# The square of the relu: from a VectorE multiplication to a ScalarE activation, in a two-phase transformer block

## The edit

For each of the 64 pairs the square of `rl` is an `ACT.Square` activation on ScalarE, right behind that pair's relu, in place of a `tensor_tensor` multiplication on VectorE. It writes the same tile in place and raises the same semaphore `sq`.

```diff
+                def square(m, pair):                     # on the scalar engine
+                    part = rl[:, 2 * pair:2 * pair + 2, :].rearrange("p k t -> p (k t)")
+                    act.wait_ge(relu, 2 * m + pair + 1)
+                    act.activation(part, part, ACT.Square).then_inc(sq, 1)
...
                     relu_of(0, 0)                        # crossing, scalar engine
+                    square(0, 0)
                     spread_diagonal(n)
                     relu_of(0, 1)
+                    square(0, 1)
                     merge_32(n, par)
...
                     relu_of(1, 0)
+                    square(1, 0)
                     relu_of(1, 1)
+                    square(1, 1)
                     ogt_high(n, 1)
...
                         for pair in range(2):            # ffn_body, scalar engine
                             relu_of(m, pair)
+                            square(m, pair)
...
-                def square(m, pair):                     # on the vector engine
-                    part = rl[:, 2 * pair:2 * pair + 2, :]
-                    dve.wait_ge(relu, 2 * m + pair + 1)
-                    dve.tensor_tensor(out=part, in0=part, in1=part, op=ALU.mult).then_inc(sq, 1)
...
                     ln_var(dve, ln, n + 2)               # crossing, vector engine
-                    square(0, 0)
-                    square(0, 1)
                     weight_low("v", [1, 2, 3])
...
                     apply_next(n + 3)
-                    square(1, 0)
-                    square(1, 1)
                     ogt_low(n, 1)
...
-                        for pair in range(2):            # ffn_body, vector engine
-                            square(m, pair)
                         for pair in range(2):
                             ka_low(m, pair)
```

## The computation

```python
xr = mu_r * x + (1.0 - mu_r) * x_prev        # x is the normed input here
xk = mu_k * x + (1.0 - mu_k) * x_prev        # x_prev: the same, one token back
r = jax.nn.sigmoid(jnp.einsum('btc,dc->btd', xr, W_r))
k = jnp.einsum('btc,dc->btd', xk, W_k)
k_act = jnp.square(jax.nn.relu(k))
out = r * jnp.einsum('btc,dc->btd', k_act, W_v)
...
x = x + gb * out
```

## The kernel as it stood

| what | value |
|---|---|
| time, median of 3 runs | 1912.61 us |
| profiled execution: its own time / its span | 1912.25 / 1910.5 us |
| granted TensorE clock over the span | 0.992 |
| busy: PE / DVE / ACT / POOL | 1855.5 / 1425.6 / 701.0 / 468.7 us |
| busy from 1420 to 1800 us (380 us): PE / DVE / ACT / POOL | 380.0 / 340.0 / 158.7 / 166.4 us |
| the 15 us from 1330 to 1345 us (in `crossing`): PE / DVE / ACT busy | 11.78 / 13.01 / 6.17 us, granted clock 0.87 |
| the 20 us from 1360 to 1380 us: PE busy | 17.61 us, granted clock 1.00 |
| relu, `rl<-bank` on ACT (L661), x64, mean | 598 ns |
| square, `rl<-rl` on DVE (L958), x64, min / median / max | 678 / 878 / 1758 ns |
| round to high part, `ka_hi<-rl` on ACT (L669), x64, mean | 619 ns |
| activation table loads on ACT (L202) | 1, 1283 ns |

### Profiler output for the unedited kernel

How to read it: one execution, slowest core, us unless ns; L and a number is a source line. 1 busy time by engine, 2 the same in 40 slices (tenths; PEclk the granted TensorE clock), 3 DMA queues, 4 the chain that set the end, 5 groups by cost and what they waited for, 6 DMA issues and landing times. The chain is left out here.

```text
span 1910.5 us, 55046 instructions
## 1 busy us (share of the span) xinstructions
PE 1855.5 (97%) x24169; PEld 1645.4 (86%) x24169; DVE 1425.6 (75%) x2853; ACT 701.0 (37%) x1364; POOL 468.7 (25%) x341
## 2 busy tenths in 40 slices
PE   5799999999999999999999999999899999999999
PEld 1588999989998999889998999987788888888887
DVE  3477677776777677776777677768798898899886
ACT  2234333343333333333334333333344344434433
POOL 2101121111211121111211121112244443444443
PEclk9899999999999999999999999999999999999999
DMA  7100001000010001000100001001111111111110
GB/s 253 67 2 25 24 25 46 25 24 24 35 36 24 24 25 46 25 24 24 44 27 24 24 24 46 24 25 57 56 67 67 49 62 67 58 54 67 67 56 34
DMA packets 42647, 84.81 MB, mean 44 GB/s; under 512 B 2325, under 2 KB 2857, under 8 KB 42409
## 3 DMA queue, kind: packets, MB, share of 16 engines
q1 hardware_dynamic: 38552, 74.46, 11.1%
q10 hardware_dynamic: 3856, 6.82, 1.0%
HBM read 47.72 MB, written 33.55 MB: 43 GB/s over the span
## 5 line engine op out<-in xcount | busy, mean ns | idle before, releaser
L130 POOL TENSOR_TENSOR ln_rs<-ln_ve,mhalf 128x2 f32<-128x2 f32 x64 | 73.1, 1142 | 986.0 <-DVE ln_ve L125 986.0
L1129 PE MATMUL bank<-hT_hi,wq_hi 128*128 128x256 f32 x512 | 152.4, 298 | 10.2 <-POOL hT_lo L503 10.2
L1129 PE MATMUL bank<-hT_hi,wk_hi 128*128 128x256 f32 x512 | 150.9, 295 | 0.0
L846 DVE TENSOR_TENSOR Tot<-Tot 128x256 f32<-128x256 f32 (+2 forms) x192 | 47.0, 245 | 134.5 <-PE lvl L1200 102.9
L136 DVE TENSOR_SCALAR xn<-xs,ln_mv,ln_rs 128x512 f32<-128x512 f32 x128 | 123.0, 1002 | 32.5 <-POOL ln_rs L130 32.5
L1129 PE MATMUL bank<-hT_lo,wq_hi 128*128 128x256 f32 x512 | 146.1, 285 | 0.0
L1129 PE MATMUL bank<-hT_hi,wq_lo 128*128 128x256 f32 x512 | 145.9, 285 | 0.0
L1129 PE MATMUL bank<-xk_hi,fk_hi 128*128 128x256 f32 x512 | 145.1, 283 | 0.0
L1129 PE MATMUL bank<-hT_hi,wk_lo 128*128 128x256 f32 x512 | 144.9, 283 | 0.0
L1129 PE MATMUL bank<-xk_lo,fk_hi 128*128 128x256 f32 x512 | 144.9, 283 | 0.0
L1129 PE MATMUL bank<-xk_hi,fk_lo 128*128 128x256 f32 x512 | 144.9, 283 | 0.0
(11 more groups left out here) (177 smaller groups left out, 5714.6 us busy)
## 6 DMA issues: line engine op xcount, KB each, us to landing
xs<-in_L_attn_x SPq DMA_DIRECT2D x32, 512.0 KB, 3.4
x_scratch<-xs SPq DMA_DIRECT2D x32, 512.0 KB, 3.0
xs<-x_scratch SPq DMA_DIRECT2D x32, 512.0 KB, 3.5
out<-xs SPq DMA_DIRECT2D x31, 512.0 KB, 2.8
mod_raw<-in_L_wmod SPq DMA_DIRECT2D x6, 1024.0 KB, 16.3
raw_q<-in_L_attn_wq ACTq DMA_DIRECT2D x1, 1024.0 KB, 9.3
raw_k<-in_L_attn_wk ACTq DMA_DIRECT2D x1, 1024.0 KB, 14.2
raw_o<-in_L_attn_wo ACTq DMA_DIRECT2D x1, 1024.0 KB, 19.1
```

The lines of the kernel that those rows point to most:

```text
L130: pool.tensor_tensor(out=ln["rs"][:, :], in0=ln["ve"][:, :], in1=mhalf[:, :], op=ALU.pow).then_inc(ln["rstd"], 1)
L846: dve.tensor_tensor(out=Tot[:, off2:off2 + cnt2], in0=t[:, :, 0], in1=t[:, :, 1], op=ALU.mult)
L1129: last = pe.matmul(dst, lhs(a, s), rhs(b, s), start=(t == 0), stop=(t == len(terms) - 1))
```

## A guess before measuring

TensorE was taken to set the time in the feed-forward blocks, leaving only two waits in the crossing to gain from: 1912.6 - 1.2 - 1.2 = 1910.2 us, 8 times in 10 within 1908.6 to 1912.2 us.

## On the chip

New time over old: 0.9984, so close to no change.

| | before | after |
|---|---|---|
| time, median (20 runs each) | 1912.99 us (1911.57 to 1915.07) | 1910.48 us (1907.73 to 1912.25) |
| after over before | | 0.9984, 95% interval 0.9977 to 0.9991 |
| profiled execution: time / span | 1912.25 / 1910.5 us | 1907.98 / 1906.2 us |
| DVE / ACT / POOL busy | 1425.6 / 701.0 / 468.7 us | 1362.2 / 740.8 / 455.3 us |
| crossing: start of block 0's gate products to start of block 1's value products | 1330.09 to 1375.25 = 45.16 us | 1330.18 to 1370.56 = 40.38 us |

The kernel is 0.16% faster: 3.1 us by the ratio (1.7 to 4.4 us), 2.5 us by the two medians. VectorE lost 63 us of busy time. The two profiled executions are 4.3 us apart: the crossing took 4.8 us less, and the last blocks 0.3 us more.

A forecast was written before the change was run, and what follows sets the result against it.

The forecast's parts named there:

- The squares of blocks 2 to 31 are worth nothing: Steady feed-forward blocks: moving 60 squares gains nothing; the last low part comes at most 0.6 us later, within 3.6 us.
- Kt comes 1.2 us sooner: Crossing, TensorE's first wait (3.1 us): without block 0's two squares ahead of fv_lo, Kt comes 1.2 us sooner.
- contention: On VectorE: longer GpSimd contention may take half a microsecond of the gain back.
- 1.2 us more at ogT_lo: Crossing, TensorE's second wait (2.4 us): without block 1's two squares ahead of ogT_lo, 1.2 us more is gained.
- A shorter first wait may spare up to 1 us of low clock: Crossing, TensorE: a shorter wait for Kt may spare some low clock (0.87 from 1330 to 1345 us), up to 1 us.
- The rival, table loads between Square and Sigmoid,: Crossing, ScalarE: loads of 1283 ns delay Kt and diagonal copies by up to 4 us, about 1914.5 us; slower: 0.05.

## Looking back

### Why the prediction came true, and where its terms were off

The prediction said 1910.2 us, from two waits of TensorE in the crossing between the attention and the feed-forward part, 1.2 us at each. The time is 1910.48 us, and by the ratio of 0.9984 the gain is 3.1 us (1.7 to 4.4 us), against the 2.4 us of the prediction. The main cause is the four squares of the crossing, and nothing in the 30 steady blocks: with those four alone on ScalarE the kernel ran at 0.9980 of before (0.9971 to 0.9989), with the other 60 alone at 1.0002 (0.9993 to 1.0011). These squares stood on VectorE ahead of operations for which TensorE was waiting, and the largest part of the gain is the wait for Kt, 2.26 us. The place and the way were right; three terms were mis-sized.

**The squares of blocks 2 to 31 are worth nothing.** Nearly so. TensorE goes from block to block in 17.53 us either way, since the operand of the value products is still there 3.2 us early (3.6 before, as 0.6 us at most was foreseen). Missed was the last block, where TensorE now waits for the low part of its keys' operand. ScalarE, with a square more to do, makes the tile h later there, and the operand follows. From the value products of the third last block to those of the last it is 34.65 us with the steady squares moved and 34.33 us without: a cost of 0.32 us, with the whole change and with the steady squares alone.

**Kt comes 1.2 us sooner.** It came 2.26 us sooner: from the first gate product of block 0 to the first product behind Kt it is 11.99 us before and 9.73 us after. ScalarE's copy of Kt stands behind a rounding that waits for VectorE's subtractions fv_lo, and these started 1.2 us sooner, as predicted. But they also took 1.07 us less. One of the three had run for 1.76 us in place of 0.68 because GpSimd's multiplication of r was at work beside it. Started sooner, all three got past, and the stall fell on xn, for which nobody was waiting. With the squares left on VectorE and only GpSimd's multiplication held back, fv_lo took the same 1.89 us for three, and the wait for Kt fell by 1.1 us. The prediction had contention, with the wrong sign: half a microsecond to be lost. The Trainium skill ("SBUF — State Buffer", "SBUF: two separate sides") says that the ports VectorE shares with GpSimd are taken exclusively, and that a VectorE operation with two SBUF inputs needs them against a GpSimd operation that reads SBUF. The trace agrees: fv_lo has two SBUF inputs, and it stood still beside GpSimd. The two took turns: GpSimd's multiplication began 0.01 us behind the first fv_lo and took 1.80 us, 0.52 us more than the 1.28 us of the same operation elsewhere, and the second fv_lo, behind it, lost 1.08 us.

**1.2 us more at ogT_lo.** Right in size: from xn's end to the products behind ogT_lo two squares, 1.20 us, are gone. Yet the wait is 2.4 us as before and not 1.2. Counted from the first product behind Kt, ogT_lo comes 2.5 us sooner, 1.20 us by the squares and 1.33 us by the next term. But TensorE reaches the wait 2.5 us sooner as well (18.9 us against 21.4 us), since all of its work in between now runs at the upper clock. So a wait that keeps its length does not show that nothing was gained there. With block 1's squares alone the wait was 1.8 us.

**A shorter first wait may spare up to 1 us of low clock.** It spared 1.33 us in the profiled execution, which is why the two profiles are 4.3 us apart and not 3. TensorE itself lost 2.5 us at the lower level before; 1.2 us of that had only shortened its wait for ogT_lo. After 3.1 us of idling TensorE ran at the lower level, and eight products took 2.05 us; after 0.9 us they took 1.13. With 12 extra products put into the 3.1 us wait they took 1.13 us as well, so it is the idling that counts. This term does not always stay: with block 0's squares alone the wait for ogT_lo grew to 3.6 us, the clock fell there, and 1.3 us came back. The terms without the clock, 2.26 + 1.20 - 0.32 = 3.14 us, are close to the 3.1 us by the ratio, but its interval of 1.7 to 4.4 us is too wide to tell whether the clock's term adds to the median execution or averages out. That stays open. The Trainium skill ("TensorE: Matmul & The Clock Gate", "HAM oscillation — how this bites in real kernels") warns of idle gaps in a kernel that bring the half clock. The traces agree: the half clock came behind waits from 2.1 to 3.6 us, but not behind each of them.

**The rival, table loads between Square and Sigmoid,** did not come about: the kernel has one table load of 1283 ns, as before, so the delays of up to 4 us that they would have brought never arose. (Its time was added up wrongly too: 1910.2 + 4 is 1914.2 us, not 1914.5.)

That the sum of 2.4 us was close is in part luck, because the terms left out were of both signs: 1.06 us more at Kt, 0.32 us less at the end. Without the GpSimd stall in the kernel before, the gain would have been near 2.1 us, by an estimate from these terms (3.14 - 1.06).

### What to carry to other kernels

Where one engine runs without gaps for 30 blocks, 60 us of work taken off another engine were worth nothing here, and a little may be lost at the end, where the blocks no longer overlap; look for the gain at the transitions, and price it by the wait that ends last there. An operation that is taken out ahead of others also changes what they run beside, so check which of them were stretched by GpSimd, and where that stall will land. Price a wait of TensorE of a few microseconds with the lower clock behind it, and see whether a shorter one only lengthens the next. Judge such a wait by when it ends, not by how long it is: its start moves as well.

### What the runs showed of the hardware

- An activation reading and writing SBUF, 128 x 512 float32, took 632 ns (Square in place); relu of the same shape out of PSUM took 597 ns. VectorE's multiplication in place took 678 ns at best and 878 ns in the median, up to 1758 ns beside GpSimd.
- GpSimd's multiplication of 128 x 512 float32 took 1.28 us in one place of the crossing after the change and 1.80 us beside fv_lo, where it cost that VectorE operation 1.08 us. Elsewhere only the one that started second lost: in the kernel before, GpSimd's next multiplication took 1.92 us, started while ka_lo was at work, and the two ka_lo kept their 1.27 us; in the steady blocks a GpSimd addition that started 0.56 us ahead of a square kept its 1.29 us, and the square took 1.28 us in place of 0.68.
- The clock's fall is not fixed by the wait alone. Behind a wait of 2.4 us for ogT_lo it stayed at the upper level in three profiles (before, the whole change, and the 60 steady squares alone; 3.0 to 3.1 us for twelve products) and fell in a fourth (all four squares of the crossing; 4.61 us). Behind one of 2.6 us, with TensorE kept busy in the wait for Kt, it stayed too (3.02 us). At the start of the crossing, where all eight kernels run the same code, the granted clock from 1312 to 1325 us was 0.74, 0.87 or 1.00. Executions of one kernel differ by up to 4.5 us with it (granted clock over the span 0.990 to 0.994).
